# Layer 0's second product made tile by tile between its gathers

### What does this kernel compute?

```python
def _gcn_layer(x, W, b, src, dst, norm, n_nodes):
    xt = x @ W
    msg = xt[src] * norm[:, None]
    agg = jax.ops.segment_sum(msg, dst, num_segments=n_nodes)
    return jax.nn.relu(agg + b)
...
norm = edge_weight * jax.lax.rsqrt(deg_out[src] * deg_in[dst] + EPS)
h6 = _gcn_layer(h5_all, W6, b6, src, dst, norm, N_NODES)   # sum 0
h7 = _gcn_layer(h6, W7, b7, src, dst, norm, N_NODES)       # sum 1
out = h7 @ Wp + bp
```

### What does the change do?

Tile t of sum 0 no longer waits for all groups. The rows are sorted by destination, so a fixed table (READY) says after which group no later one should touch tile t, with seven groups of margin. Four groups behind that, TensorE turns the tile, ScalarE copies it, TensorE multiplies it (the bias is now a first product of a row of ones with the bias row), ScalarE rectifies it straight from PSUM, and SyncE stores it. Three tiles are left behind the last group. VectorE tests once, after group 8, whether any group comes later than the table allows, or has a window wider than 64 nodes; if so, all tiles are made again after the sums. The clearing of the sums goes from GpSimd to ScalarE, in two instructions behind the last sum.

```diff
+DONE = [max(0, ((g - 7) * 242) >> 10) for g in range(NGR)]
+READY = [min([g for g in range(NGR) if DONE[g] > t], default=NGR) for t in range(NT)]
+TAIL = min(t for t in range(NT) if READY[t] + AHEAD >= NGR)
+EARLY = {READY[t] + AHEAD: t for t in range(TAIL)}
...
+            def store_tiles(k, tab):
+                for t in range(NT):
+                    if 2 <= t <= TAIL:
+                        tile_landed(k, t - 2)
+                    if t == TAIL:
+                        tile_landed(k, t - 1)
+                    sp.wait_ge(s_put, NT * k + t + 1)
+                    sp.dma_start(tab[t * P:(t + 1) * P, 0:D], staged(t)).then_inc(s_st[t % 2], 16)
+                    if k == TAB2 and READY[t] <= 2 * ROUND < READY[min(t + 1, NT - 1)]:
+                        load_rows_again()
+                for b in range(2):
+                    sp.wait_ge(s_st[b], stores_before(k + 1, b))
+                sp.sem_inc(s_stg, NT - TAIL)
...
-            clear_behind(s_tt)
             table_stored(TAB2)
+            po.wait_ge(s_sums, 1)
             gather_edges(1, tab2, D)
...
+            def early_turn(t):
+                pe.wait_ge(s_free, 4 + READY[t])
+                if 0 < t <= TAIL:
+                    pe.wait_ge(s_ft, t)
+                for c in range(KC):
+                    last = pe.transpose(early_f(t)[:, c * P:(c + 1) * P], sums(t)[:, c * P:(c + 1) * P], IDN[:, :])
+                last.then_inc(s_tt, 1)
+
+            def second_product(into, turned_rows):
+                pe.matmul(into, ONE[0:1, :], BA[0:1, :], start=True, stop=False)
+                for c in range(KC):
+                    last = pe.matmul(into, turned_rows[:, c * P:(c + 1) * P], WA[:, c * D:(c + 1) * D],
+                                     start=False, stop=(c == KC - 1))
+                return last
+
+            def early_product(t):
+                pe.wait_ge(s_ft, t + 1)
+                if 0 < t <= TAIL:
+                    pe.wait_ge(s_put, NT * TAB2 + t)
+                second_product(early_p(t), FT0[t % 2]).then_inc(s_u2, 1)
...
+                    if layer == 0 and g in EARLY:
+                        early_turn(EARLY[g])
+                    if layer == 0 and g - 1 in EARLY:
+                        early_product(EARLY[g - 1])
+                if layer == 0:
+                    for t in range(TAIL, NT):
+                        early_turn(t)
+                    for t in range(TAIL, NT):
+                        early_product(t)
...
             sum_edges(0)
-            tile_products(WA, s_u2, s_a2, 0)
-            pe.wait_ge(s_a2, NT)
+            pe.wait_ge(s_put, NT * (TAB2 + 1))
             sum_edges(1)
...
+            def copy_early(t):
+                ac.wait_ge(s_tt, t + 1)
+                if t >= 2:
+                    ac.wait_ge(s_u2, t - 1)
+                ac.activation(FT0[t % 2], early_f(t), ACT.Copy).then_inc(s_ft, 1)
+
+            def rectify(t):
+                ac.wait_ge(s_u2, t + 1)
+                if 2 <= t < TAIL + 2:
+                    ac.wait_ge(s_stg, NT * TAB2 + t - 1)
+                ac.activation(staged(t), early_p(t), ACT.Relu).then_inc(s_put, 1)
...
                 if g + 2 < NGR:
                     scale_selection(g + 2)
+                if g in EARLY:
+                    copy_early(EARLY[g])
+                if g - 2 in EARLY:
+                    rectify(EARLY[g - 2])
+            rectify(TAIL - 1)
+            for t in range(TAIL, NT):
+                copy_early(t)
+            for t in range(TAIL, NT):
+                rectify(t)
...
+            ac.wait_ge(s_sums, 1)
+            for first, end in ((0, U), (U, NT + 1)):
+                ac.activation(ACC[:, first * D:end * D], ZERO[:, :].to_broadcast([P, (end - first) * D]), ACT.Copy)\
+                    .then_inc(s_accz, 1)
...
-                with ve.If(window_count(ENG.DVE, NG) > 0):
+                with ve.If(window_count(ENG.DVE, NG + (layer == 0)) > 0):
+                    if layer == 0:
+                        ve.wait_ge(s_put, NT * (TAB2 + 1))
+                        ve.wait_ge(s_stg, NT * (TAB2 + 1))
...
+                    if layer == 0:
+                        redo_second()
...
                     ve.sem_inc(s_free, 1)
                     settle()
+                    if g == RS_:
+                        look_for_late_groups()
...
+                    if layer == 1 and not g:
+                        ve.wait_ge(s_accz, 3)
                     ve.wait_ge(s_p, NGR * layer + g + 1)
...
-            for t in range(NT):
-                ve.wait_ge(s_u2, t + 1)
-                if t >= U:
-                    ve.wait_ge(s_put, NT * TAB2 + t - U + 1)
-                ve.tensor_tensor(TU[:, t % U * D:(t % U + 1) * D], slot_p(t), BA[:, :], ALU.add).then_inc(s_a2, 1)
```

More of the change, by code:

```diff
@@ L53 @@
 DG = D + EM
+DONE = [max(0, ((g - 7) * 242) >> 10) for g in range(NGR)]
+READY = [min([g for g in range(NGR) if DONE[g] > t], default=NGR) for t in range(NT)]
+TAIL = min(t for t in range(NT) if READY[t] + AHEAD >= NGR)
+EARLY = {READY[t] + AHEAD: t for t in range(TAIL)}
+assert len(EARLY) == TAIL and NT - TAIL == 3 and READY[TAIL - 1] + AHEAD + 2 == NGR
 EPS_LN = 1e-5
@@ L134, in gnn_ffn @@
         BASE = sb("BASE", [1, NG], i32)
-        EXTRA = sb("EXTRA", [1, NG + 1], i32)
+        EXTRA = sb("EXTRA", [1, NG + 2], i32)
         EWX = sb("EWX", [P, 2 * Q])
@@ L237, in gnn_ffn @@
         FT = [WORK[:, 8960 + k * D:8960 + (k + 1) * D] for k in range(BK)]
+        FT0 = [XT[:, 2 * Q * P + k * D:2 * Q * P + (k + 1) * D] for k in range(2)]
+        STAGED = [XIN[:, 3 * Q * P:3 * Q * P + D], BB[:, :], SEL[4][:, 0:D]]
+        REDO, REDO_T, REDO_Y = FT0[0], FT0[1], STAGED[0]
+        BOUND = WORK[0:1, RS_ * Q * ROW1 + NPW:RS_ * Q * ROW1 + NPW + NGR]
+        LATE = WORK[0:1, RS_ * Q * ROW1 + NPW + NGR:RS_ * Q * ROW1 + NPW + NGR + 2]
+        assert RS_ * Q * ROW1 + NPW + NGR + 2 <= 14912
         XG = [WORK[:, RS_ * Q * ROW1 + k * D:RS_ * Q * ROW1 + (k + 1) * D] for k in range(2)]
@@ L308, in gnn_ffn @@
         s_nm, s_scl = sem("norms_ready"), sem("selection_scaled")
-        s_u2, s_a2 = sem("second_product"), sem("second_product_biased")
+        s_u2, s_rd = sem("second_product"), sem("rows_redone")
         s_u3, s_h7, s_d3, s_a3 = sem("third_up"), sem("third_hidden"), sem("third_product"), sem("third_added")
@@ L398, in turned, with early_f, early_p, staged @@
             return 2 if n == 1 else BK
+        def early_f(t):
+            return PS[4 if t <= TAIL else t - TAIL - 1][:, 0:D]
+        def early_p(t):
+            return PS[5 if t <= TAIL else t - TAIL + 1][:, 0:D]
+        def staged(t):
+            return STAGED[t % 2 if t < TAIL + 2 else 2]
+        def stores_before(k, b):
+            return 16 * sum(((NT + 1 - b) // 2 if j == TAB2 else U * (4, 3)[b]) for j in range(k))
         def slot_f(t, n):
@@ L468, in store_table, with tile_landed, store_redone @@
                     if i:
-                        sp.wait_ge(s_st[1 - b], 16 * U * ((4, 3)[1 - b] * k + (i - 1) // 2 + 1))
+                        sp.wait_ge(s_st[1 - b], stores_before(k, 1 - b) + 16 * U * ((i - 1) // 2 + 1))
                         sp.sem_inc(s_stg, U)
-                sp.wait_ge(s_st[0], 16 * U * 4 * (k + 1))
+                sp.wait_ge(s_st[0], stores_before(k, 0) + 16 * U * 4)
                 sp.sem_inc(s_stg, U)
+            def tile_landed(k, t):
+                sp.wait_ge(s_st[t % 2], stores_before(k, t % 2) + 16 * (t // 2 + 1))
+                sp.sem_inc(s_stg, 1)
+            def store_tiles(k, tab):
[11 more added lines that the diff above has]
+                sp.sem_inc(s_stg, NT - TAIL)
+            redone = sp.alloc_register("redone_rows")
+            sp.reg_mov(redone, 1)
+            def store_redone(tab):
+                with sp.If(window_count(ENG.SP, NG + 1) > 0):
+                    with sp.Fori(0, NT) as t:
+                        sp.wait_ge(s_rd, sp.snap(redone))
+                        sp.sem_inc(s_tick, 1)
+                        sp.dma_start(tab[ts(t, P), 0:D], REDO_Y).then_inc(s_rs, 16)
+                        sp.reg_add(redone, redone, 1)
+                    sp.nop()
             sp.wait_ge(s_metad, 32)
@@ L508, in _, with load_rows_again @@
                 sp.dma_start(CNT[:, :], degrees_d[1:2, :].rearrange("a (t p) -> p (a t)", p=P)).then_inc(s_cld, 16)
-            sp.wait_ge(s_free, 4 + 2 * ROUND)
-            sp.dma_start(X[:, 0:PXT * D].rearrange("p (t d) -> p t d", d=D),
-                         x[0:PXT * P, :].rearrange("(t p) d -> p t d", p=P)).then_inc(s_x, 16)
+            def load_rows_again():
+                sp.wait_ge(s_free, 4 + 2 * ROUND)
+                sp.dma_start(X[:, 0:PXT * D].rearrange("p (t d) -> p t d", d=D),
+                             x[0:PXT * P, :].rearrange("(t p) d -> p t d", p=P)).then_inc(s_x, 16)
+            store_tiles(TAB2, tab2)
+            store_redone(tab2)
             sp.wait_ge(s_sums, 1)
@@ L515, in _ @@
```

(78 more changed lines are left out.)

### Where does the old version spend its time?

How to read it: one execution, slowest core, us unless ns; L and a number is a source line. 1 busy time by engine, 2 the same in 40 slices (tenths; PEclk the granted TensorE clock), 3 DMA queues, 4 the chain that set the end, 5 groups by cost and what they waited for, 6 DMA issues and landing times.

```text
span 6392.6 us, 48486 instructions
## 1 busy us (share of the span) xinstructions
PE 3586.6 (56%) x14635; PEld 2655.5 (42%) x14636; DVE 2555.1 (40%) x6862; ACT 944.1 (15%) x2636; POOL 3536.4 (55%) x3848
## 2 busy tenths in 40 slices
PE   6755444445544434358984444444645555546899
PEld 6643333334433333246663333333533333334566
DVE  7666555455343333335542322222422222224344
ACT  6313222223100000003320000000200000004222
POOL 7635666665566666640006666666466666664222
PEclk9877677767776767679996676666866666667999
DMA  3423333333333333320013333333333333334321
GB/s 83 118 73 111 90 92 92 92 89 88 100 92 88 93 88 93 92 66 20 18 35 90 95 90 92 95 92 90 96 91 91 91 90 92 91 89 133 113 95 50
DMA packets 281388, 556.21 MB, mean 87 GB/s; under 512 B 86340, under 2 KB 167093, under 8 KB 280995
## 3 DMA queue, kind: packets, MB, share of 16 engines
q0 software_dynamic: 168496, 457.67, 25.4%
q1 hardware_dynamic: 105510, 88.58, 4.5%
q10 hardware_dynamic: 7118, 6.83, 0.5%
HBM read 494.11 MB, written 61.72 MB: 87 GB/s over the span
## 4 chain that ended last, share of the span: by engine, by line
another core or an unknown queue 32%; PE 32%; DVE 15%; issue 14%; POOL 2%; ACT 2%; DMA 2%; DVEq 2%; SPq 0%; ACTq 0%; POOLq 0%
PE PSA L786 13%; DVE ACC L1556 4%; PE PSA L1041 3%; PE PSA L1027 3%; PE PSA L936 3%; PE PSA L952 3%; DVE XIN L1529 2%; POOL WORK L612 2%; PE PSA L749 1%; DVE XIN L1703 1%; PE PSA L860 1%; DVE XT L1529 1%; PE PSA L743 1%; ACT ACC L1085 1%
## 5 line engine op out<-in xcount | busy, mean ns | idle before, releaser
L612 POOL DMA_INDIRECT WORK<-tab,SRC x3240 | 3073.8, 949 | 2173.1 <-issue 985.6
L786 PE MATMUL PSA<-WORK,XIN 128*128 128x256 f32 x3928 | 1304.8, 489 | 1511.6 <-issue 548.0
L1556 DVE TENSOR_TENSOR ACC<-ACC,PSA 64x256 f32 x1664 | 696.5, 419 | 3006.8 <-remote 2245.0
L786 PEld LDWEIGHTS PSA<-WORK,XIN 128*128 128x128 f32 x3928 | 941.7, 248 | 1843.9 <-issue 1523.9
L786 PE MATMUL PSA<-WORK,XT 128*128 128x256 f32 x2552 | 837.7, 482 | 979.2 <-issue 388.5
L786 PEld LDWEIGHTS PSA<-WORK,XT 128*128 128x128 f32 x2552 | 600.3, 244 | 1192.3 <-issue 992.1
L1119 ACT ACTIVATE WORK<-PSA 128x256 f32<-128x256 f32 x147 | 54.6, 376 | 1515.4 <-PE PSA L847 1492.7
L1529 DVE TENSOR_TENSOR XIN<-PSA,DST 128x512 f32<-128x512 f32 x378 | 256.2, 679 | 1.8 <-DVE PSA L1540 1.8
L1041 PE MATMUL PSA<-ACC,WORK 128*128 128x256 f32 (+1 forms) x1024 | 230.3, 379 | 0.0
L1027 PE MATMUL PSA<-WORK,ACC 128*128 128x489 f32 (+1 forms) x512 | 213.6, 578 | 0.4 <-ACT WORK L1316 0.4
L1041 PEld LDWEIGHTS PSA<-ACC,WORK 128*128 128x128 f32 (+1 forms) x1024 | 185.7, 185 | 31.4 <-issue 3.5
(11 more groups left out here) (298 smaller groups left out, 3638.6 us busy)
## 6 DMA issues: line engine op xcount, KB each, us to landing
WORK<-tab,SRC POOLq DMA_INDIRECT x3240
ACC<-in_L_ffn_w SPq DMA_DIRECT2D x16, 1024.0 KB
tab<-WORK SPq DMA_DIRECT2D x98, 128.0 KB, 1.8
tab<-ACC SPq DMA_DIRECT2D x98, 128.0 KB, 1.8
slots_x<-FILL SPq DMA_DIRECT2D x4, 2080.0 KB
ACC<-slots_x SPq DMA_DIRECT2D x8, 910.0 KB
before_y<-X SPq DMA_DIRECT2D x7, 896.0 KB
X<-in_x ACTq DMA_DIRECT2D x1, 6144.0 KB
```

The costliest lines, as they stand in the source:

```text
L612: po.indirect_dma_start(out=rows[:, 0:width], out_offset=None, in_=tab[:, :], in_offset=bass.IndirectOffsetOnAxis(ap=SRC[:, c:c + 1].bitca ...
L786: last = pe.matmul(PS[h][:, 0:D], chosen[:, j * P:(j + 1) * P], rows[:, 0:D], start=(j == 0), stop=(j == Q - 1))
L1556: return ve.tensor_tensor(rows, rows, PS[h][half, 0:D], ALU.add)
```

### What were the times without the change?

| what | value |
|---|---|
| time, median of 3 runs | 5667.22 us (5661.37 to 5669.6) |
| span of the profiled execution | 6392.6 us |
| busy TensorE (PE) | 3586.6 us, 56% of the span |
| busy VectorE (DVE) | 2555.1 us, 40% |
| busy ScalarE (ACT) | 944.1 us, 15% |
| busy GpSimd (POOL) | 3536.4 us, 55% |
| gathers on GpSimd (L612) | 3240, 3073.8 us busy, 949 ns each |
| landing of one tile's store, median | 1.8 us |

### What was expected?

GpSimd's gathers were taken to pace layer 0, with a gatherless 57.4 us stretch behind it. Cutting that to 11 us gained 46 us, stores cost 1 us: predicted 5622 us, range 5604 to 5642.

### Did it help?

Run time went down by 0.89%.

The kernel after takes 5615.35 us (median of 4 runs, 5612.51 to 5617.49); the kernel before, measured beside it, takes 5666.41 us (5661.37 to 5669.6). The ratio is 0.9911 with a 95% interval of 0.99 to 0.9923: 51.06 us, or 0.9%, faster.

What follows compares the result with a forecast made beforehand.

Steps and rivals of the forecast that it cites:

- the stretch before: Between layer 0's last addition and layer 1's first gather: 57.4 us without gathers, 49 tiles at 1.17 us each.
- gain of 46 us: Between the two gathered layers: what taking 46 tiles out of the 57.4 us saves, with 11 us left.
- the tail: Three tiles left behind layer 0's last group: turns, copies, products, rectification, store and semaphore hops, 11 us in all.
- hops of semaphores: Signalling between engines for the three tiles behind the last group, included in the 11 us without a separate size.
- the early tiles fit under the gathers: In layer 0, 46 tiles fit because GpSimd's gathers set the pace, 587 in 860 us, 1.46 us each.
- 106 us of waits for freed rows: GpSimd's waits in layer 0, read from the profile; if the product chain caused them, early tiles would lengthen layer 0.
- this step: Fitting 46 tiles into layer 0: each adds 2 us of TensorE and 0.8 of ScalarE per 4.2 groups of 5.9 us.
- The way to the other side: Layer 0: early tiles stand in the chain freeing rows, 1.3 us each, adding 60 us, time 5681 us; slower given 0.05.
- The stores inside sum 0: Early tiles' stores in layer 0: 6.4 MB more on transfer engines a third busy, costing 1 us.
- called hidden: Clearing of the sums on ScalarE between the layers: lies under the first gathers' flight.
- No tile was made again: Test for late groups in layer 0: no late group seen, so nothing is redone.

Runs made afterwards that it cites:

- second trace: The kernel before, unchanged, profiled once more for a trace agreeing with its timed runs: span 5666.9 us, timed run 5668.84 us.

### Why was the prediction right?

- The main cause: the stretch between the two sums, in which nothing is gathered, went from 58.95 to 8.94 us in traces whose spans agree with the timed runs. That is 50.0 of the 51.1 us between the two spans (51.06 us between the medians). With 26 instead of 3 tiles left behind the last group, and all else of the change in place, 43.9 us of the gain were lost in seven of ten runs (median 5659.24 us) and more than all of it in the other three (5702 to 5706 us).
- The prediction read 57.4 us for the stretch before (measured without disturbance: 58.95) and summed 11 us for what stays behind the last group; 8.94 us were measured. The gain of 46 us was therefore 4 us too small for this stretch; 1.6 us of that come from the stretch before, 2.1 from the tail, and the rest from rounding 46.4 down. The tail's named steps were sized well: two microseconds for turns and copies, 1.6 for a product (three of them, if the 1.6 is meant for each), 0.42 and 1.8 are 9.0 us. Measured were 1.37 us from the last addition to the first bias product, 5.13 for the three products at full clock, 0.4 for the rectification and 2.0 from the store to the gather. What did not come is the 2 us that the prediction added for hops of semaphores.
- That the early tiles fit under the gathers was right, for a stronger reason than the one given. The prediction took a pace of 1.46 us per gather and 106 us of waits for freed rows from a profiled execution that was longer than the timed ones. In the traces that agree with the timed runs a gather starts every 1.25 us (0.95 busy and 0.30 between), and in the kernel after GpSimd waits for freed rows no more than 0.3 us at a time from 380 us on. Between the early wait for freed rows and their end, sum 0's gathers take 944.73 us before and 944.79 us after, although TensorE has 142 us more work in them.
- Two sizes in this step were wrong in the unsafe direction, and the tiles fitted all the same. A tile was said to add 2 us of TensorE in 4.2 groups of 5.9 us; it took 142.1 / 45 = 3.16 us, and four gathers take 5.0 us. TensorE was still busy for only 616 of 944 us, 57 us more than before; most of the difference lies in the sum's products, which took 0.47 and 0.46 us each among the early tiles against 0.51 and 0.52 before.
- The way to the other side, that a tile's turn, copy and product stand in the chain that frees rows and cost 1.3 us each, did not come about. With TensorE's early turns and products made twice, the kernel took 5619.55 us, 4.2 us more, where 60 us would have been 1.3 us for each tile. Its trace has one wait of GpSimd that the kernel after lacks, of 4.57 us, at a time when VectorE was still working off earlier rows and had stood still for TensorE's products for 10.0 us. So that chain exists, but it was felt only there. A group's four gathers take 5.0 us and VectorE can work off a group in 3.1 us, which leaves time to spare once the earlier rows are done.
- The stores inside sum 0 were priced at 1 us (the 6.4 MB named are those of all 49 tiles; 46 are 6.0 MB). The 944.79 us of gathers include them and the 944.73 us do not, so no price is visible.
- The clearing of the sums, moved to ScalarE in two instructions, was called hidden, and is: it ends at 1354.46, and the first addition of sum 1 starts at 1355.88, when its first product is ready. It was 1.4 us from being the later one.
- No tile was made again: the first gather of sum 1 came 8.94 us after the last addition, in which 49 products at 0.69 + 1.13 us have no room.

### What carries over to other kernels?

Where one engine's issue sets the pace of a phase, do the next phase's work under it, part by part as the parts are finished. What that gives is the length of the stretch between the two phases, less what must stay behind the last part; the first is read from a timeline of the kernel before. Before a wait inside such a phase is taken for the limit, compare the profiled span with the timed runs: here 106 us of waits and a pace of 1.46 us stood in a profiled execution of 6392.6 us and were gone in one of 5666.9 us. Work under the pace-setter was free here except while a backlog was being worked off behind it.

### What did the runs show of the hardware that was not expected?

With 26 tiles behind the last group, one execution had TensorE busy from 1340 to 1420 us without a gap, with turns, a product of one row with the bias, and four instructions of the real product by turns, and its granted clock was 0.50 all that time (1.2 GHz of its two levels, 1.2 and 2.4 GHz). The clock had been 1.00 up to 1339, over a pause of 1.18 us before the first turn at 1338.05, and fell behind it, so that it averaged 0.93 from 1336 to 1340. A tile then took 3.58 us. Three of the ten runs were 42.9 to 46.9 us above the others' median of 5659.24, about what the half clock costs over 26 tiles by the estimate of 1.79 us for each (26 x 1.79 = 47 us). The whole runs' mean clocks point the same way, 0.811 in the three and 0.818 in the seven on average, which is about 80 us more at half clock; the single values overlap (0.808 to 0.814 and 0.812 to 0.823).

The kernel before does turns and products in the same place without the bias row. In its second trace the clock rose there, and the three tiles of the kernel after ran at 1.00 throughout. The first two rows are of the kernel before, the third of the kernel after:

```profile
1342.00:1350.00 8.00, 8.00 (x43) 6.78 (x42) 2.66 (x7) 4.30 (x13) 1.59 (x1) 0.93 0.33 113
1350.00:1360.00 10.00, 10.00 (x57) 8.61 (x56) 4.07 (x10) 6.20 (x18) 1.59 (x1) 1.00 0.35 118
...
1336.00:1345.00 9.00, 6.60 (x28) 4.01 (x26) 5.78 (x19) 3.86 (x8) 0.00 (x0) 1.00 0.19 61
```

The Trainium skill, page "TensorE: Matmul & The Clock Gate", section "What's actually happening", says that "the default state is throttled, and activity releases the throttle". The kernel before's stretch agrees with it; the 80.00 us of 80.00 busy at 0.50 do not, if busy time in the trace is what it means by activity. What decides between the two levels was not tried: the bias row and the order of turns and products both differ from the kernel before, and by the times the same program fell on either side from run to run.
